# A transformer stage on one core: every engine's program reordered as a deeper cyclic plan, with q and k both scaled on Pool, negated maxima and a bias as a weight row

## What was changed

Only `transformer` and the layout of its weights change. Each engine's loop gets a new order and new lags (w2 at lag 10, its result added at 11, with up to 18 steps behind the last tile), most buffers are doubled or more (`c1` has 16), and most waits in the steady part that other waits imply are dropped. Work moves: the clamp of the sums of squares, the variance's epsilon and the normalised row go from DVE to Pool; Pool takes one power over 16 columns instead of two over 8, and scales q as well as k; DVE's maxima come out negated, without the multiplication by q's factor, and the exponential has no scale operand; the bias b2 is a 342nd row of w2, with a constant unit in b1, and the add of b2 on Pool leaves.

```diff
-HCH = [(0, 128), (128, 128), (256, HID - 256)]
+HCH = [(0, 128), (128, 128), (256, HID + 1 - 256)]
...
+    w2 = np.concatenate([f["L1_ffn_w2"], f["L1_ffn_b2"][:, None], pad[:, 1:]], 1)
+    unit = np.tile(np.array([0.125, 8.0], np.float32)[None, :, None], (DEPTH, 1, 1))
...
 # Pool, all of its work per step, in order
-  lag 3: c1b = c1 + b2
-  lag 0: nc.gpsimd.tensor_tensor(rn[:, k % 2, 8:16], ss[:, k % 2, 8:16], nhalf, ALU.pow)
-         kn = t1[:, INNER:] + t2[:, INNER:];  qk[:, k % 2, 0:INNER] = t1[:, 0:INNER] + t2[:, 0:INNER]
-         qk[:, k % 2, INNER:] = kn * rn[:, k % 2, 8:16]
-         nc.gpsimd.tensor_tensor(rn[:, k % 2, 0:8], ss[:, k % 2, 0:8], nhalf, ALU.pow)
-  lag 3: rstd = ve ** nhalf
-  lag 4: c1b += x1 (second layer);  odd n, lags 5 and 4: hh = ag * gl
+  lag 6: nc.gpsimd.tensor_scalar(xh, c1[:, k % 16, 0:2, :], mv, rstd, ALU.subtract, ALU.mult)
+  lag 10: c1x = c1 + x1 (second layer);  odd n, lags 10 and 9: hh = ag * gl
+  lag 1: raw = t1 + t2                            # 1024 columns
+  lag 1: nc.gpsimd.tensor_scalar_max(ssm[:], ss[:, k % 3, :], 1e-24)
+         nc.gpsimd.tensor_tensor(rn[:, k % 3, :], ssm[:], nhalf to 16 columns, ALU.pow)
+  lag 5: ve = mv + 1e-5;  rstd = ve ** nhalf
+  lag 1: qk = raw * rn                            # 1024 columns
...
 # DVE
-  nc.vector.reduce_max(mx, bank[:, SB[par], :]);  nb = mx * -1.0 * rn[:, k % 2, 0:8]
+  nc.vector.tensor_reduce(by_half(nb, par), bank[:, SB[par], :], X, ALU.max, negate=True)
...
 # ACT
-  nc.scalar.activation(pa, bank[:, SB[par], b * S:(b + 1) * S], ACT.Exp, bias=nb, scale=rn, accum_out=ls)
+  nc.scalar.activation(pa, bank[:, SB[par], b * S:(b + 1) * S], ACT.Exp, bias=nb, accum_out=ls)
...
 # order of PE in a step (lag in brackets)
-  v (1), q and k turned (1), q k (0), cT (7), both halves of p turned (2), scores (1), shift (3), xh turned (4),
-  p v (2), w1 (4), w2 (6), wo (2)
+  p v (4), shift (5), xh turned (6), q k (0), k turned (2), q turned (2), wo (4), v (2), cT (11),
+  p of odd heads turned (3), scores (2), p of even heads turned (3), w1 (6), w2 (10)
```

More of the change, by code:

```diff
@@ L860, in transformer @@
 def transformer(nc, g, bank, out_dram, own, sb, sem):
[L863 to L868, removed]
+    sq = sb("sq", [128, 2, 2 * INNER], ctx=own)
+    ss = sb("ss", [128, 3, 16], ctx=own)
+    ssm = sb("ssm", [128, 16], ctx=own)
+    rn = sb("rn", [128, 3, 16], ctx=own)
+    t1 = sb("t1", [128, 2, 2 * INNER], ctx=own)
@@ L877, in transformer @@
[L877 to L880, removed]
+    rl = sb("rl", [128, 2, 4], ctx=own)
+    pT = sb("pT", [128, 2, 2, 4, S], ctx=own)
+    oT = sb("oT", [128, 2, INNER], ctx=own)
+    c1 = sb("c1", [128, 16, 3, DH], ctx=own)
+    c1x = sb("c1x", [128, 8, D], ctx=own)
     stats = sb("stats2", [128, 6], ctx=own)
-    mv = sb("mv2", [128, 2], ctx=own)
+    mv = sb("mv2", [128, 3, 2], ctx=own)
@@ L893, in transformer @@
[L893 to L903, removed]
+    xh = sb("xh2", [128, 2, D], ctx=own)
+    xhT = sb("xhT", [128, 2, S], ctx=own)
@@ new lines, in transformer @@
+    ag = sb("ag", [128, 4, 2, 3 * S], ctx=own)
+    gl = sb("gl", [128, 4, 3 * S], ctx=own)
+    hh = sb("hh", [128, 4, 3 * S], ctx=own)
+    (add_sb, ag_sb, c1_sb, c1x_sb, c2_sb, cT_ps, gl_sb, h_ps, h_sb, hh_sb, kT_ps, kT_sb, mv_sb, nb0_sb,
+     nb1_sb, oT_sb, o_ps, p0_sb, p1_sb, pT0_ps, pT0_sb, pT1_ps, pT1_sb, pn0_sb, pn1_sb, qT_ps, qT_sb,
+     qk_ps, qk_sb, rn_sb, rstd_sb, s_ps, sq_sb, ss_sb, st_sb, t_sb, v_ps, v_sb, w1_ps, w2_ps, wo_ps,
+     xhT_ps, xhT_sb, xh_sb) = (
+        sem("d_" + n, own) for n in (
+            "add_sb ag_sb c1_sb c1x_sb c2_sb cT_ps gl_sb h_ps h_sb hh_sb kT_ps kT_sb mv_sb nb0_sb nb1_sb "
+            "oT_sb o_ps p0_sb p1_sb pT0_ps pT0_sb pT1_ps pT1_sb pn0_sb pn1_sb qT_ps qT_sb qk_ps qk_sb rn_sb "
+            "rstd_sb s_ps sq_sb ss_sb st_sb t_sb v_ps v_sb w1_ps w2_ps wo_ps xhT_ps xhT_sb xh_sb ").split())
@@ L904, in transformer @@
+    ssm_sb, ve_sb, rl0_sb, rl1_sb = (sem("d_" + n, own) for n in ("ssm_sb", "ve_sb", "rl0_sb", "rl1_sb"))
+    stored = sem("d_stored", own)
     cT_ready = g["cT_ready"]
-    LAG = 7
-    STEPS = NV + LAG + 1
-    FIRST = 10
+    STEPS = NV + 18
     Q, K, VB, TA, TB, OB = 0, 1, 2, 5, 6, 7
@@ L920, in wait @@
             eng.wait_ge(semaphore, value)
-    def edge(eng, n, semaphore, value, most=None):
-        if n < FIRST or n >= NV:
-            wait(eng, semaphore, value, most)
+    flat = lambda ap: ap.rearrange("p a s -> p (a s)")
     heads = lambda ap: ap.rearrange("p (h d) -> p h d", d=DH)
     halves = lambda ap: ap.rearrange("p (w d) -> p w d", w=2)
+    by_half = lambda ap, par: ap.rearrange("p (b w) -> p w b", w=2)[:, par]
     with nc.Block() as block:
@@ L938, in _ @@
             for n in range(STEPS):
-                k, there = tile_of(n, 1)
+                k, there = tile_of(n, 4)
                 if there:
[L941 to L954, removed]
+                    if k < 3 or k >= 29:
+                        wait(pe, c1_sb, k)
+                    pe.wait_ge(pT0_sb, k + 1)
+                    for b in range(4):
+                        for par in range(2):
+                            h = 2 * b + par
+                            ins = nc.tensor.matmul(bank[64 * par:64 * par + 64, OB, b * S:(b + 1) * S],
+                                                   v[:, k % 3, h * DH:(h + 1) * DH], pT[:, k % 2, par, b, :], start=True,
+                                                   stop=True)
+                    ins.then_inc(o_ps, 1)
@@ new lines, in _ @@
+                k, there = tile_of(n, 5)
+                if there:
+                    if k >= 31:
+                        wait(pe, c1_sb, k + 1)
+                    nc.tensor.matmul(bank[:, VB, 0:DH], g["shift"][:], c1[:, k % 16, 2, :], start=True,
+                                     stop=True).then_inc(h_ps, 1)
+                k, there = tile_of(n, 6)
+                if there:
+                    pe.wait_ge(xh_sb, k + 1)
+                    turn(TA, lambda b: xh[:, k % 2, :], 1, xhT_ps)
@@ L978, in _ @@
-                k, there = tile_of(n, 1)
+                    wait(pe, c2_sb, k - 8)
+                    if k < 4:
+                        wait(pe, qk_sb, k + 1)
+                    turn(TB, lambda b: qk[:, k % 2, INNER + b * 128:INNER + (b + 1) * 128], 4, kT_ps)
+                k, there = tile_of(n, 2)
+                if there:
+                    wait(pe, xhT_sb, k - 3)
+                    turn(TA, lambda b: qk[:, k % 2, b * 128:(b + 1) * 128], 4, qT_ps)
+                k, there = tile_of(n, 4)
@@ new lines, in _ @@
+                if there:
+                    if k < 2 or k >= 30:
+                        wait(pe, oT_sb, k + 1)
+                    for b in range(4):
+                        ins = nc.tensor.matmul(bank[:, OB, 0:D], oT[:, k % 2, b * 128:(b + 1) * 128],
+                                               g["wo"][:, k // B, b * D:(b + 1) * D], start=(b == 0), stop=(b == 3))
+                    ins.then_inc(wo_ps, 1)
+                k, there = tile_of(n, 2)
+                if there:
+                    if k < 4:
+                        wait(pe, h_sb, k - 2)
+                    if k < 2:
+                        wait(pe, v_sb, k)
+                    nc.tensor.matmul(bank[:, VB, :], g["cT"][:, k, :], g["wqkv"][:, k // B, 2 * INNER:], start=True,
+                                     stop=True).then_inc(v_ps, 1)
@@ new lines, in _ @@
+                k, there = tile_of(n, 11)
+                if there and k < B:
+                    pe.wait_ge(c1_sb, k + 8)
+                    turn(OB, lambda b: g["ctok"][:, k + B, :], 1, cT_ps)
+                k, there = tile_of(n, 3)
+                if there:
+                    if k >= 31:
+                        wait(pe, pn1_sb, k + 1)
+                    if k < 8 or k >= 24:
+                        wait(pe, kT_sb, k + 2, 32)
+                    turn(TB, lambda b: pa[:, k % 2, 1, b, :], 4, pT1_ps)
@@ L994, in _ @@
                 if there:
[L996 to L1001, removed]
-                if there:
[L1003 to L1027, removed]
+                    if k >= 31:
+                        wait(pe, xhT_sb, k - 2)
+                    if k >= 31:
+                        wait(pe, pn0_sb, k + 1)
+                    turn(TA, lambda b: pa[:, k % 2, 0, b, :], 4, pT0_ps)
+                k, there = tile_of(n, 6)
+                if there:
+                    if k >= 29:
+                        wait(pe, ag_sb, k)
+                    if k >= 29:
+                        wait(pe, xhT_sb, k + 1)
+                    wait(pe, t_sb, k + 7, 32)
                     for j in range(2):
@@ L1041, in _ @@
                                                g["w2"][0:w, k // B, b * D:(b + 1) * D], start=(b == 0), stop=(b == 2))
                     ins.then_inc(w2_ps, 1)
-                k, there = tile_of(n, 2)
-                if there:
-                    pe.wait_ge(oT_sb, k + 1)
-                    for b in range(4):
```

(199 more changed lines are left out.)

183 lines of the change are left out of this document (33 added, 150 removed).

## The program it belongs to

```python
def _layer(x, wqkv, qs, ksc, wo, lg, lb, w1, b1, w2, b2):     # x: 16 x 128 x 128
    h = shift_token(x)                       # upper half of the features from the token before
    q, k, v = split(h @ wqkv)                # 8 heads of 64
    q = l2norm(q) * qs;  k = l2norm(k) * ksc
    q, k = rotary_xpos(q, k)
    o = local_attention(q, k, v)             # scores * 8, mask, softmax, @ v
    x = x + o @ wo
    h = shift_token(x)
    h = layernorm(h) * lg + lb
    a, g = split(h @ w1 + b1)                # 2 x 341
    return x + (a * gelu(g)) @ w2 + b2
for l in range(2): x = _layer(x, ...)
```

## Where the time went without the edit

| | before |
|---|---|
| median of 3 runs | 768.28 us (767.94 to 768.41) |
| the profiled execution: its own time | 769.26 us |
| its span in the trace | 767.5 us |
| PE busy | 638.6 us (83%) |
| weight loads of PE busy | 508.9 us (66%) |
| DVE busy | 463.9 us (60%) |
| ACT busy | 374.6 us (49%) |
| Pool busy | 371.8 us (48%) |

### Profiler output for the unedited kernel

The page is one execution under the profiler, slowest core; times in us unless marked ns, Lnnn a source line. Parts: engine busy times, 40 slices in busy tenths (PEclk is TensorE's granted clock), DMA queues, the critical chain, the costliest instruction groups (busy, mean ns, idle before and its releaser), DMA issues.

```text
span 767.5 us, 13824 instructions
## 1 busy us (share of the span) xinstructions
PE 638.6 (83%) x4680; PEld 508.9 (66%) x4680; DVE 463.9 (60%) x1012; ACT 374.6 (49%) x1019; POOL 371.8 (48%) x362
## 2 busy tenths in 40 slices
PE   6510299999689999995789899999999999999976
PEld 4410178778579999994456667666676776766755
DVE  4872033333133333333678788889889898898853
ACT  1100022332223233221467688777887778877671
POOL 1767100000077000003467677777786787877733
PEclk9655599999979999997899999999999999999997
DMA  7611422346347655600000000000000000000000
GB/s 266 262 41 49 141 69 84 102 123 209 132 134 223 215 199 172 204 37 0 1 1 1 1 1 2 1 2 1 2 1 3 1 5 8 8 5 8 6 8 17
DMA packets 26274, 52.68 MB, mean 69 GB/s; under 512 B 3428, under 2 KB 17300, under 8 KB 25952
## 3 DMA queue, kind: packets, MB, share of 16 engines
q1 hardware_dynamic: 18784, 45.25, 17.7%
q0 software_dynamic: 2048, 3.96, 1.6%
q10 hardware_dynamic: 5376, 2.62, 1.1%
HBM read 43.67 MB, written 8.39 MB: 68 GB/s over the span
## 4 chain that ended last, share of the span: by engine, by line
PE 21%; DVE 19%; issue 9%; ACT 4%; POOL 2%; DVEq 0%; POOLq 0%; ACTq 0%
PE bank L1030 6%; DVE t L1157 5%; DVE ss L1146 4%; PE bank L1047 3%; PE bank L943 3%; PE bank L1040 3%; PE bank L935 3%; PE bank L962 3%; DVE pa L1133 2%; DVE xh L1140 2%; DVE qkT L1123 2%; DVE t L1155 2%; ACT sq L1058 2%; ACT pa L1102 1%; POOL kn L1227 1%
## 5 line engine op out<-in xcount | busy, mean ns | idle before, releaser
L1221 POOL TENSOR_TENSOR rn<-ss,nhalf 128x8 f32<-128x8 f32 x32 | 52.7, 1648 | 165.2 <-DVE ss L1148 163.7
L1102 ACT ACTIVATE pa<-bank,nb,rn 128x128 f32<-128x128 f32 x256 | 113.1, 462 | 26.4 <-DVE nb L1168 26.3
L719 POOL DMA_INDIRECT gy<-ybuf,gidx x32 | 32.0, 999 | 137.6 <-POOLq L536 128.1
L576 PE MATMUL bank<-xsT,w 128*128 128x384 f32 (+1 forms) x256 | 79.1, 446 | 2.2 <-DMA w<-in_w 2.2
L664 DVE TENSOR_TENSOR h<-sg,bank 128x384 f32<-128x384 f32 (+1 forms) x64 | 31.2, 488 | 76.6 <-ACT sg L621 76.6
L621 ACT ACTIVATE sg<-bank 128x384 f32<-128x384 f32 (+1 forms) x64 | 28.0, 437 | 84.0 <-PE bank L576 82.2
L1030 PE MATMUL bank<-xhT,w 128*128 128x128 f32 x384 | 52.7, 289 | 19.3 <-DVE t L1157 15.0
L816 PE MATMUL bank<-x1Ts,wsel 128*128 128x128 f32 x512 | 64.5, 281 | 0.4 <-issue 0.4
L1030 PEld LDWEIGHTS bank<-xhT,w 128*128 128x128 f32 x384 | 47.2, 198 | 26.1 <-issue 24.7
L962 PE MATMUL bank<-wqkv,cT 128*128 128x512 f32 x128 | 62.5, 612 | 0.9 <-PEq L706 0.9
L816 PEld LDWEIGHTS bank<-x1Ts,wsel 128*128 128x128 f32 x512 | 61.7, 197 | 0.7 <-issue 0.7
(11 more groups left out here) (153 smaller groups left out, 1526.6 us busy)
## 6 DMA issues: line engine op xcount, KB each, us to landing
wsel<-in_wskill SPq DMA_DIRECT2D x32, 768.0 KB, 4.3
w<-in_w SPq DMA_DIRECT2D x8, 512.0 KB, 3.7
xbuf<-zero SPq DMA_DIRECT2D x4, 640.0 KB, 10.1
xs<-xbuf SPq DMA_DIRECT2D x8, 320.0 KB, 4.0
w<-in_w SPq DMA_DIRECT2D x8, 256.0 KB, 3.2
wqkv<-in_wqkv SPq DMA_DIRECT2D x1, 1536.0 KB, 15.1
ybuf<-ys ACTq DMA_DIRECT2D x8, 192.0 KB, 3.7
xT<-in_xT SPq DMA_DIRECT2D x4, 256.0 KB, 3.6
```

Source lines behind the costliest of these rows:

```text
L576: ins = nc.tensor.matmul(bank[:, 2 * (u % 2) + j, 0:HALF[k]], w12[:, p, j * FF + f * 128:j * FF + (f + 1) * 128], xsT[:, p, starts[k]:star ...
L1102: ins = nc.scalar.activation(pa[:, par, b, :], bank[:, SB[par], b * S:(b + 1) * S], ACT.Exp, bias=nb[:, k % 2, h:h + 1], scale=rn[:, k % 2 ...
L1221: nc.gpsimd.tensor_tensor(rn[:, k % 2, 8:16], ss[:, k % 2, 8:16], g["nhalf"][:].to_broadcast([128, 8]), ALU.pow).then_inc(rnk_sb, 1)
```

## On the chip

Faster: a run takes 4.6% less time than it did.

The kernel after takes 731.25 us (median of 4 runs, 730.38 to 733.18) against 768.11 us before: a ratio of 0.9535, 95% interval 0.9497 to 0.9572. The profiled execution took 730.38 us, its span is 728.4 us.

The account below looks back on a forecast made before the run. PE was taken to bound the transformer's steady part, at 11.3 us a tile instead of 11.9: 17 us gained over 28.6 tiles, less 1 us for fill and drain, gave 752 us, range 741 to 765.

Parts of the forecast that it names:

- Pool's total: Pool's work in the transformer's steady part, 9.1 us a tile before, estimated at 10.3 to 10.6 us, just under PE's floor.
- PE's floor: PE's least time in the transformer's steady part: near 11.1 us a tile of 11.9, as no matmul is removed.
- jitter: Waits expected to remain in the transformer's steady part, for which 11.3 us a tile was taken.
- 28.6 tiles: The tiles between 400 and 740 us of the kernel before, each to gain 0.6 us, 17 us in all.
- Fill and drain: The transformer's ends, 350 to 400 and 740 to 768 us: more stages in flight were to add 1 us.
- About 1 us a tile: DVE's relief in the transformer: scaled maxima, clamp, normalised row and one small add leave it, about 1 us a tile.
- The strongest way to end slower: Pool with its semaphore round trips stretches to 12.1 us, fill and drain add 5 us: 779 us; slower had 0.14.

## Afterwards

### Why the kernel became faster, and why by more than forecast

**The main cause.** In the old plan dependences closed into rings within one step: chains of waits that lead from the projection of one tile's q and k over other engines to the projection of the next. They held a tile at 11.9 us. The new plan spreads the ring through Pool over two steps and makes the other shorter than PE's work, and the moved operations take DVE below PE's length (9.8 us a tile, against 11.1 of 11.6 us where they were left on DVE). So PE runs 99% busy (197.6 of 200 us) at 10.8 us a tile. Both parts are needed. The new operations in the old plan made the kernel 7.2% slower, 821.4 us; the new plan with the old operations took 760.5 us, 1.0% less than the kernel before; both together take 731.3 us, 4.7% less. By themselves the parts add up to a loss. That the rings held the old plan is shown by runs; that DVE's load held the new plan with the old operations is read from its trace, and no run shows it apart.

**The rings.** In the old plan the projection fills two PSUM banks, ACT squares them, and DVE sums the squares and forms the rotary products from the banks. Only then may w1, the feed-forward's first matmuls for an earlier tile, overwrite these banks, and w2, wo, v and the transposes of q and k stand behind w1 in PE's order, ahead of the next projection. Moving w1 behind w2 and wo, with no operation changed, gave 755.4 us (1.6% less than before) and took away all of PE's idle time ahead of w1. The second ring runs through Pool: a tile's q and k, added and scaled there, are transposed just before the next projection. With q scaled there as well, in the old plan, the way from the projection to the transposed q and k took a whole step of 13.2 us, with PE, the fullest engine, 84% busy. In the new plan this chain through Pool takes longer but is not a ring of one step any more. A tile of the kernel after, in its timeline (start and duration in us, engine, line):

```profile
570.86 1.88 PE L954 MATMUL bank<-wqkv,cT 128*128 128x512 f32 x4
...
573.12 1.09 ACT L1084 ACTIVATE sq<-bank 128x1024 f32<-128x1024 f32 x1
...
576.28 1.28 DVE L1107 TENSOR_TENSOR t<-bank,rot 128x512 f32<-128x512 f32 x2
...
578.25 1.50 PE L1022 MATMUL bank<-xhT,w 128*128 128x128 f32 x12
...
580.89 2.35 POOL L1213 TENSOR_TENSOR raw<-t 128x1024 f32<-128x1024 f32 x1
...
588.35 1.90 POOL L1230 TENSOR_TENSOR qk<-raw,rn 128x1024 f32<-128x1024 f32 x1
...
594.27 0.60 PE L922 MATMUL bank<-eye,qk 128*128 128x128 f32 x4
```

From projection to scaled q and k it is 19.4 us (590.25 less 570.86), and the transposes at 594.27 us still have 4.0 us to spare, because they stand two steps after the projection. The first ring is still one of a single step: w1 starts at 578.25 us, 0.7 us after the rotary products of the same step end (577.56 us). It hardly holds PE up here because more of PE's work stands ahead of w1, and less behind it: from w1 to the next projection it is 3.5 us (to 581.77 us), where it was 4.7 us before (618.91 to 623.62 us). Which share the buffers, the order and the dropped waits have was not tried apart.

**Direction and bound: right, one term by luck.** The forecast was that PE bounds the steady part, that its waits for DVE would mostly go, and that Pool would stay just under PE. PE's idle time ahead of w1 fell from 14.0 to 1.1 us, and Pool needs 10.5 us a tile (48.5 of 50 us at 10.8), inside the forecast 10.3 to 10.6. Pool's total came out right because misses offset one another: the power over 16 columns took 3.2 and not 2.9 us, and the normalised row, the clamp and the small add took 1.6 and not 1 us, while the scaling of q and k (1.90 us together, where twice 1.04 was reckoned) and the feed-forward's product (1.00 us, 1.21 before) came out shorter.

**PE's floor: wrong, the larger part.** The forecast took PE's busy time, 46.5 of 50 us at 11.9 us a tile, for its floor of 11.1 us, added 0.2 us of jitter and said 11.3. Measured are 10.8 us, with PE idle 0.1 us of it: 0.5 us on each of 28.6 tiles, 14 of the 21 us that the forecast missed. The floor was too high because busy time is not work alone. PE's program has the same 4,680 matmuls in all of these kernels, but between 450 and 650 us PE is busy 11.1 us a tile with the new operations in the old plan (168.8 of 200 us at 13.2 us a tile), 11.2 with w1 moved behind w2 and wo (193.8 of 200 us at 11.5), 10.7 in the kernel after and 10.6 in the kernel after with Pool's power over 8 columns instead of 16. The kernel with w1 moved also shows that a PE 97% busy need not be at its floor; how far below 10.6 us the floor lies is open. The likely reason, which is an argument and not shown: a matmul that nothing follows at once counts to its own end (277 ns in the mean for w1, where 260 of them take 33.3 us, 128 ns each), so waits hide in the busy time.

**Fill and drain: wrong in sign, the smaller part.** The forecast added 1 us. By its own count of 28.6 tiles the 1.1 us a tile are 31 us, and the ends brought the rest: 6 of the 37 us between the medians, 8 of the 39.1 us between the two profiled spans. The transformer's first squares start at the same time, 353.19 us before and 352.76 us after. In the fill, PE's idle time between 350 and 450 us fell from 19.7 us (16.07 us up to 400 us and 3.65 us in the line below) to 13.8 us.

```profile
400.00:450.00 50.00, 46.35 (x354) 34.09 (x352) 42.18 (x85) 36.83 (x106) 35.03 (x32) 0.97 0.00 1
```

The projections run ahead there: 7 tiles after the first, the squares start 59.5 us later (412.23 less 352.76) instead of 82.5 us (435.69 less 353.19). The drain gives some of it back, as the forecast's reason said: from the last tile's squares to the end it is 56.0 us (728.4 less 672.37) instead of 46.6 us.

**DVE: the moves right in kind, their size not.** About 1 us a tile was to leave DVE. Its busy time fell from 10.4 us a tile (219.0 of 250 us) to 9.8 us (181.0 of 200 us), because the division of the probabilities, twice a tile, went from 0.72 to 1.04 us in the mean. It stretches beside Pool's operations: with Pool's power over 8 columns instead of 16 it took 0.81 us. Left on DVE in the new plan, the moved operations kept it 96% busy (191.6 of 200 us) and the tile at 11.6 us.

**The strongest way to end slower** was Pool stretched past PE. Something near it is visible only in the last tiles, 11.2 us apart, and there it goes over DVE: a division beside Pool's add takes up to 2.8 us, and w1 waits for the rotary products behind it. With Pool's power over 8 columns, which took 1.15 us a tile off Pool (10.49 to 9.34 us), the last tiles stayed at 10.6 us and the kernel took 725.4 us.

### What to carry to other kernels

Before a reordered kernel is costed by engine totals, follow the rings: from an instruction through every engine to the same instruction of the next tile, including the wait for a bank or buffer to be read. A ring closed within one step sets the step's length however idle the engines are (13.2 us with no engine over 85% busy). Moving the consumer to a later step, as the new plan does with the transposes, takes it out of the step; moving one writer behind other work, as was tried alone, makes it shorter. And PE's busy time over a stretch with waits is here an upper bound of its floor (11.1 us where 10.6 was reached): leave room below it in the range.

### What the runs showed of the hardware

- Operations of DVE on SBUF were held up by Pool. In the new plan with the old operations a multiplication of 128x8 took 0.94 us in the mean against 0.17 us in the kernel before, and where it took 1.22 us it ended within 0.03 us of Pool's add; the division of the probabilities took 0.72 us in the mean before and 1.1 us after (450 to 690 us), up to 2.8 us beside Pool's add. The Trainium skill, page "SBUF — State Buffer", section "Who interferes with whom", says that a VectorE instruction with two SBUF inputs contends with a GpSimd instruction that reads SBUF, and that the port pair they share is locked exclusively; by that, the trace agrees for both operations, which have two SBUF inputs.
- The exponential lost 0.08 us when its scale became a constant: 383 ns (128x128, after) against 462 ns, 256 times, and 462 ns again where the scale came back. The Trainium skill, page "ScalarE: Activation LUTs", section "What ACT_TABLE_LOAD costs", gives about 93 ns for each operand that is a pointer to one value a partition; the trace shows 79 ns, which is what counts here.
- A power on Pool costs by the column: 548 ns for one, 1,645 for eight, 2,929 for sixteen in the mean with the new operations in the old plan, and 3,203 in the mean after the change.
